# Two cross-attention loops on one set of buffers and counters: the first loop's last items prepare the second layer's first contexts

**Profile.** One profiled execution on the slowest core, in us unless ns is written; L12 is line 12 of the kernel. 1 busy time (PEld: TensorE's weight loads), 2 busy tenths in 40 slices (PEclk: granted clock), 3 DMA queues, 4 the chain that ended last, 5 costly groups with the idle time before them and its releaser, 6 DMA issues. The chain is left out here.

```text
span 1832.4 us, 56969 instructions
## 1 busy us (share of the span) xinstructions
PE 1684.8 (92%) x20868; PEld 1353.2 (74%) x20868; DVE 1324.7 (72%) x3011; ACT 1135.2 (62%) x1485; POOL 628.4 (34%) x577
## 2 busy tenths in 40 slices
PE   4688779999999999999998689999999999999994
PEld 4544447878888888888887468888888888888874
DVE  3566477878888888888874567777777777777746
ACT  1255555666666666666664556666666666666651
POOL 1377554545555555555540211111111111111103
PEclk9899989999999999999999889999999999999987
DMA  3000045565555555555652366666666666666620
GB/s 92 1 1 0 1 107 131 135 131 137 138 138 139 138 138 138 139 138 140 139 109 50 91 138 141 139 138 138 138 138 140 138 139 138 138 138 141 130 54 21
DMA packets 92241, 206.97 MB, mean 113 GB/s; under 512 B 53532, under 2 KB 59452, under 8 KB 92156
## 3 DMA queue, kind: packets, MB, share of 16 engines
q1 hardware_dynamic: 90188, 204.85, 50.4%
q10 hardware_dynamic: 1968, 0.96, 0.2%
HBM read 51.83 MB, written 0.92 MB: 29 GB/s over the span
## 5 line engine op out<-in xcount | busy, mean ns | idle before, releaser
L987 DVE TENSOR_REDUCE c_part_max<-ps 128x1 f32<-128x500 f32 x1344 | 827.9, 670 | 239.4 <-PE ps L1100 230.0
L1020 ACT ACTIVATE c_probs<-ps 125x896 f32<-125x896 f32 x768 | 700.8, 917 | 222.4 <-PE ps L1124 141.0
L1124 PEld LDWEIGHTS ps<-c_q_op,c_k_op 103*125 103x125 f32 x3072 | 430.3, 190 | 154.6 <-issue 66.3
L1124 PE MATMUL ps<-c_q_op,c_k_op 103*125 103x224 f32 x3072 | 482.3, 287 | 28.5 <-issue 12.8
L1100 PE MATMUL ps<-c_k_hi,c_q_blk 128*128 128x500 f32 x1344 | 502.6, 444 | 5.0 <-DVE c_k_lo L978 2.8
L936 POOL TENSOR_TENSOR c_q_op<-c_q_parts,quad_mask 96x224 fp32r<-96x224 f32 x256 | 135.3, 558 | 892.7 <-DMA c_q_parts<-oT_all 703.2
L1140 PE MATMUL ps<-c_probs,c_v_op 125*32 125x168 f32 (+1 forms) x12288 | 327.0, 263 | 0.0
L1140 PEld LDWEIGHTS ps<-c_probs,c_v_op 125*32 125x32 f32 x12288 | 286.4, 111 | 44.0 <-ACT c_probs L1020 14.8
L1100 PEld LDWEIGHTS ps<-c_k_hi,c_q_blk 128*128 128x128 f32 x1344 | 225.9, 190 | 79.3 <-DVE c_part_max L987 52.6
L1081 PE MATMUL ps<-c_ctxT,wk 128*128 128x500 f32 x384 | 199.2, 604 | 0.5 <-ACT c_ctxT L1027 0.5
L1112 PE MATMUL ps<-wv,c_ctxT 128*125 128x128 f32 x1536 | 193.5, 276 | 0.0
(11 more groups left out here) (139 smaller groups left out, 1354.2 us busy)
## 6 DMA issues: line engine op xcount, KB each, us to landing
c_k_op<-c_k_hi SPq DMA_DIRECT2D x512, 187.5 KB, 5.4
c_raw<-in_ctx_dram SPq DMA_DIRECT2D x64, 750.0 KB
c_k_op<-c_k_lo SPq DMA_DIRECT2D x256, 187.5 KB, 5.4
c_q_parts<-q_hi SPq DMA_DIRECT2D x512, 7.0 KB, 4.1
c_q_parts<-oT_all SPq DMA_DIRECT2D x256, 7.0 KB, 2.9
x_all<-in_x_dram SPq DMA_DIRECT2D x1, 896.0 KB, 6.3
out_dram<-p_yb SPq DMA_DIRECT2D x8, 112.0 KB, 1.8
w<-in_L_xattn_ff_w_dram ACTq DMA_DIRECT2D x1, 256.0 KB, 6.7
```

What stands on the lines that cost most here:

```text
L987: nc.vector.tensor_reduce(part_max[:, i // 3, i % 3:i % 3 + 1], ps[:, 4 + i % 3, 0:JB], AX.X, ALU.max).then_inc(m["max_done"], 1)
L1020: nc.scalar.activation(probs[(NT * u + n) % NB][:, :].rearrange("p (a n) -> p a n", a=2), ps[0:JP, 2 * k:2 * k + 2, 0:2 * GT], ACT.Exp).th ...
L1124: mm = nc.tensor.matmul(ps[0:JP, 2 * k + g // 2, GT * (g % 2):GT * (g % 2) + GT], k_op[u][:, g, JP * n:JP * n + JP], q_op[u][:, g, :, :].r ...
```

**Old kernel.**

| | before |
|---|---|
| time, median of 3 runs | 1834.23 us (1829.28 to 1836.32) |
| profiled execution: its time, its span | 1834.17 us, 1832.4 us |
| mean granted TensorE clock | 0.971 |
| PE busy | 1684.8 us (92%) |
| PE weight loads busy | 1353.2 us (74%) |
| DVE busy | 1324.7 us (72%) |
| ACT busy | 1135.2 us (62%) |
| POOL busy | 628.4 us (34%) |
| DMA | 206.97 MB, mean 113 GB/s |

**Reference program.**

```python
# layer 0 (32 items, 56 tokens, 16 heads of 8)
result = tgt + self_attention(layernorm(tgt))            # causal
xq, xs = layernorm(result), layernorm(src)               # src = ctx_1024 [32, 1500, 128]
k2, v2 = split(xs @ ed_wkv)
result = result + softmax(xq @ ed_wq . k2 * scale) . v2 @ ed_wproj + ed_bproj
result = result + relu(layernorm(tgt) @ ff_w1 + ff_b1) @ ff_w2 + ff_b2
# layer 1, on x = result; k = v = ctx_1024, not normalised
q_, k_, v_ = x @ Wq + bq, k @ Wk + bk, v @ Wv + bv
out = softmax(q_ . k_ / sqrt(8)) . v_ @ Wo + bo
return layernorm(x + out) * ln_g + ln_b
```

**Change tried.** The buffers of the cross loops are allocated once, and both loops count items on one set of semaphores: layer 0 has items 0 to 31, layer 1 has items 32 to 63. The last two items of layer 0 get the kinds "leave" and "bridge". Item 30 ("leave") transposes the raw context of item 32 and projects the first two thirds of its keys with layer 1's weights. Item 31 ("bridge") projects the last third, copies these keys into `k_op`, projects the values of item 32 and transposes the context of item 33. The two contexts are loaded during the last items of layer 0. The prologue of layer 1 keeps the copies and the masking of the queries, the 21 row maxima of item 32 and two key projections of item 33; its memsets, its rows of ones, its first transposes, keys, values and key copies go. The first context of layer 0 is normalised in place by VectorE inside self-attention, two tiles in each of its last six steps, and no longer at the head of the cross loop.

```diff
@@ build
             with ExitStack() as own:
                 before_cross(nc, s, own, ps, x, ctx, mask, w, c0)
+            with ExitStack() as loops:
+                t = cross_buffers(nc, loops)
+                with ExitStack() as own:
+                    cross_attention(nc, s, own, ps, ctx, 0, c0, t)
+                with ExitStack() as own:
+                    after_cross(nc, s, own, ps, 0, out)
+                with ExitStack() as own:
+                    cross_attention(nc, s, own, ps, ctx, 1, c0, t)
             with ExitStack() as own:
-                cross_attention(nc, s, own, ps, ctx, 0, c0)
...
+                after_cross(nc, s, own, ps, 1, out)
+def normalise_context(nc, dve, c0, tiles):
+    raw, mv, rstd, m = c0["raw"][0], c0["mv"][0], c0["rstd"][0], c0["m"]
+    if tiles[0] == 0:
+        dve.wait_ge(m["rstd_done"], 1)
+    for n in tiles:
+        xh = nc.vector.tensor_scalar(raw[:, n, :], raw[:, n, :], mv[:, n, 0:1], rstd[:, n:n + 1], ALU.subtract, ALU.mult)
+    if tiles[-1] == NT - 1:
+        xh.then_inc(m["normed"], 1)
@@ self_attention, vector_step
         if has(-2):
             normalise(dve, p - 2, u)
+        if isinstance(p, int) and p >= NP - 4:
+            normalise_context(nc, dve, c0, range(2 * (p - NP + 4), 2 * (p - NP + 4) + 2))
@@ cross_attention
+    FIRST, LAST = B * layer, B * layer + B - 1
+    m = c0["m"]
...
+    def second(q):
+        return layer == 1 or isinstance(q, int) and q >= B
+    def source_ready(q, u):
+        return loaded(q, u) if second(q) else (m["normed"], q + 1)
+    def weights(q):
+        return (s["wk1"], s["wv1"]) if second(q) else (s["wk0"], s["wv0"])
...
     def tensor_step(pe, b, u, first, kind):
-        prepare, ahead = kind != "last", kind == "full"
+        prepare, ahead = kind != "last", kind not in ("no context", "last")
         def maxima(count):
-            if prepare:
+            if prepare and kind != "bridge":
...
-        if ahead:
+        if ahead and kind != "bridge":
             project_keys(pe, b + 2, 0, u, False)
...
     def kind_of(b):
-        return "last" if b == B - 1 else "no context" if b == B - 2 else "full"
+        if layer == 0:
+            return "bridge" if b == LAST else "leave" if b == LAST - 1 else "full"
+        return "last" if b == LAST else "no context" if b == LAST - 1 else "full"
@@ SyncE
+            copy_queries(sp, FIRST, 0, layer == 0)
+            if layer == 0:
+                sp.wait_ge(m["transposed"], 2)
+                load(sp, 2, 0)
+                copy_keys(sp, 0, 0, True)
+            copy_queries(sp, FIRST + 1, 1, layer == 0)
             if layer == 1:
-                load(sp, 0, 0)
-                load(sp, 1, 1)
...
+                load_after_transposes(sp, FIRST + 2, 0)
+                load_after_transposes(sp, FIRST + 3, 1)
...
+                if layer == 0 and b >= LAST - 2 and b < LAST:
+                    sp.wait_ge(m["normed"], b + 2)
+                    load(sp, b + 3, 1 - b % 2)
@@ ScalarE
-            ones_of_keys(act, 0)
-            read_ctxT(act, 0, 0, 0)
...
+            if layer == 0:
+                ones_of_keys(act, 0)
+                read_ctxT(act, 0, 0, 0)
...
@@ TensorE
-            transpose_ctx(pe, 0, 0, 0, (0, 0), True)
...
+            if layer == 0:
+                transpose_ctx(pe, 0, 0, 0, (0, 0), True)
+                transpose_ctx(pe, 0, 0, 1, (1, 1), True)
+                for a in range(3):
+                    project_keys(pe, 0, a, 0, True)
             for i in range(NM):
-                score_for_max(pe, 0, 0, i)
-                if i == 2:
+                score_for_max(pe, FIRST, 0, i)
+                if layer == 0 and i == 2:
                     project_values(pe, 0, 0, (2, 0), False)
...
```

More of the change, by code:

```diff
@@ L94, in build @@
                 before_cross(nc, s, own, ps, x, ctx, mask, w, c0)
-            with ExitStack() as own:
-                cross_attention(nc, s, own, ps, ctx, 0, c0)
[L97 to L102, removed]
+            with ExitStack() as loops:
[6 more added lines that the diff above has]
+                    cross_attention(nc, s, own, ps, ctx, 1, c0, t)
+            with ExitStack() as own:
+                after_cross(nc, s, own, ps, 1, out)
 def before_cross(nc, s, own, ps, x, ctx, mask, w, c0):
@@ L829, in _, with cross_buffers @@
             run_steps(pe, tensor_step, -3, (2, NP - 4), NP + 2, NP)
-def cross_attention(nc, s, own, ps, ctx, layer, c0):
+def cross_buffers(nc, own):
     def sb(name, shape, dt=F32):
[L844 to L864, removed]
@@ new lines, in sb, with two @@
+        return own.enter_context(nc.sbuf_tensor(f"c_{name}", shape, dt))
+    def two(name, shape, dt=F32):
+        return [sb(f"{name}{u}", shape, dt) for u in range(2)]
+    return {"ctxT": sb("ctxT", [C, J]), "k_hi": sb("k_hi", [C, J], F32R), "k_lo": sb("k_lo", [C, J], F32R),
+            "k_op": two("k_op", [KROWS, G, J], F32R), "v_op": two("v_op", [JP, NT, VW]),
+            "q_blk": two("q_blk", [C, H, T], F32R), "q_parts": two("q_parts", [96, G, T]),
+            "q_op": two("q_op", [KROWS, G, GH, T], F32R), "part_max": sb("part_max", [128, SM, 3]),
+            "negmax": sb("negmax", [128, SM]), "probs": [sb(f"probs{u}", [JP, HT]) for u in range(NB)]}
@@ new lines, in cross_attention @@
+def cross_attention(nc, s, own, ps, ctx, layer, c0, t):
+    raw, stats, mv, ve, rstd = c0["raw"], c0["stats"], c0["mv"], c0["ve"], c0["rstd"]
+    xhat = raw if layer == 1 else [own.enter_context(nc.sbuf_tensor(f"c_xhat{u}", [JP, NT, C], F32)) for u in range(2)]
+    ctxT, k_hi, k_lo, k_op, v_op = t["ctxT"], t["k_hi"], t["k_lo"], t["k_op"], t["v_op"]
+    q_blk, q_parts, q_op = t["q_blk"], t["q_parts"], t["q_op"]
+    part_max, negmax, probs = t["part_max"], t["negmax"], t["probs"]
+    FIRST, LAST = B * layer, B * layer + B - 1
+    m = c0["m"]
@@ L874, in queries_copied, with key_bias @@
         return m[f"q_copied{u}"], CPY // 2 * (q - u) + CPY
-    source_ready = (lambda q, u: (m["normed"], q + 1)) if layer == 0 else loaded
+    def second(q):
[4 more added lines that the diff above has]
+        return (s["wk1"], s["wv1"]) if second(q) else (s["wk0"], s["wv0"])
+    def key_bias(q):
+        return s["cols"][:, BK:BK + 1] if second(q) else s["kv_bias"][:, 0:1]
     PROLOGUE_SLOTS, ITEM_SLOTS = 6, 16
@@ L889, in tile_slot @@
     def tile_slot(b, n, kind):
-        if kind == "full":
+        if kind in ("full", "leave", "bridge"):
             return slot(b, TILE_SLOT[n]), TILE_SLOT[n] % 2
@@ L898, in load @@
     def load(sp, q, u):
-        load_context(nc, sp, ctx, raw[u], q, m[f"loaded{u}"])
+        load_context(nc, sp, ctx, raw[u], q - B if second(q) else q, m[f"loaded{u}"])
     def copy_keys(sp, q, u, first):
@@ L916, in copy_queries @@
             for g in range(G):
-                rows = src[32 * g:32 * g + 32, bass.ds(q * T, T)]
+                rows = src[32 * g:32 * g + 32, bass.ds((q - FIRST) * T, T)]
                 sp.dma_start(q_parts[u][32 * part:32 * part + 32, g, :],
@@ L924, in block_queries @@
             pool.wait_ge(m["max_scored"], NM * (q - 1))
-        qT = s["q_hi"][:, bass.ds(q * T, T)].bitcast(F32)
+        qT = s["q_hi"][:, bass.ds((q - FIRST) * T, T)].bitcast(F32)
         nc.gpsimd.tensor_tensor(q_blk[u][:, :, :], qT.unsqueeze(1).to_broadcast([C, H, T]),
@@ L941, in ones_of_values @@
         nc.gpsimd.memset(v_op[u][:, :, :], 1.0).then_inc(m["value_ones"], 1)
[L943 to L949, removed]
     def normalise(pool, q, u, first):
@@ L978, in low_keys @@
         nc.vector.scalar_tensor_tensor(out=k_lo[:, JB * a:JB * a + JB], in0=ps[:, 4 + a, 0:JB],
-                                       scalar=k_bias, in1=k_hi[:, JB * a:JB * a + JB].bitcast(F32),
+                                       scalar=key_bias(q), in1=k_hi[:, JB * a:JB * a + JB].bitcast(F32),
                                        op0=ALU.add, op1=ALU.subtract).then_inc(m["k_lo_done"], 1)
@@ L1010, in read_sums @@
         dve.wait_ge(m["summed"], NT * (b + 1))
-        nc.vector.tensor_copy(s["oT_all"][:, :, bass.ds(b * T, T)],
+        nc.vector.tensor_copy(s["oT_all"][:, :, bass.ds((b - FIRST) * T, T)],
                               ps[:, 7, 0:GT].rearrange("p (k t) -> p k t", t=T)).then_inc(m["sums_read"], 1)
@@ L1035, in high_keys @@
             act.wait_ge(m["copied"], CPY * q)
-        nc.scalar.activation(k_hi[:, JB * a:JB * a + JB], ps[:, 4 + a, 0:JB], ACT.Identity, bias=k_bias
+        nc.scalar.activation(k_hi[:, JB * a:JB * a + JB], ps[:, 4 + a, 0:JB], ACT.Identity, bias=key_bias(q)
                              ).then_inc(m["k_hi_done"], 1)
@@ L1065, in transpose_ctx @@
             pe.wait_ge(*source_ready(q, u))
+        rows = raw if second(q) or isinstance(q, int) and q == 0 else xhat
         for n in range(8 * part, 8 + 4 * part):
-            mm = nc.tensor.transpose(ps[:, 2 * k + n // 4 - 2 * part, JP * (n % 4):JP * (n % 4) + JP], xhat[u][:, n, :],
```

(127 more changed lines are left out.)

**Forecast.** TensorE was taken to fill both loops' steady items, a chain of waits to set the time at the seams, where the change acts. Terms: 21 + 2.7 - 5 - 1 - 1, about 17 us saved, giving 1817 us, range 1809 to 1826.

**Effect.** The kernel now needs 0.6% less time.

| | before | after |
|---|---|---|
| time, median | 1831.24 us (1827.47 to 1836.32) | 1819.92 us (1816.53 to 1829.41) |
| ratio, 95% interval | | 0.994, 0.992 to 0.9961 |
| profiled execution: its time, its span | 1834.17 us, 1832.4 us | 1829.41 us, 1826.9 us |

The change made the kernel 11.3 us faster, 0.6%; 17 us were forecast. In a second set of runs, taken for the experiments, it was 6.9 us or 0.4% (1826.64 us before, 19 runs; 1819.72 after, 10 runs): the kernel after gave the same time in both sets, the kernel before did not. The profiled execution of after is the slowest of its six, so the table of steps further down has further traces of both kernels.

A forecast was written before the change was run, and what follows sets the result against it.

The forecast's parts named there:

- The shorter prologue of the second loop: Layer 1's prologue: keys and copies are there beforehand, so the first score comes near 1041.5 instead of 1062.59, 21 us earlier.
- The work moved into items 30 and 31: End of layer 0's loop: moved projections and transposes partly fill TensorE's idle time; charged 3.5 us (item 31) and 1.5 (item 30).
- two context loads [...] meet the next keys' copies on the DMA queues: I charge 1: First item of layer 1: two context loads, issued behind all query copies, meet the next keys' copies; 1 us lost.
- The early normalisation: First seam: ScalarE's 2.66 us idle wait for the transposes goes; normalising inside self-attention gives back about 1 us.
- The rival, layer 1's items lengthened by the shared buffers and counts: Layer 1's TensorE-bound items each 0.8 us longer, 26 us lost, ending at 1843 us; chance of slower 0.03.

**Why the prediction was right, and which term was mis-sized.**

The main cause of the outcome: between the two loops the change saves some 16 us up to the second loop's second item, since the keys of the loop's first item are projected and copied while the first loop still runs; and 9 to 14 us of that are given back one item later, where the key copies of item 33 run against two context loads. From the maxima of item 31 (the last of the first loop) to those of item 34 (the third of the second loop) the kernel before took 128.4, 129.2 and 128.3 us in three traces, the changed one 121.9 and 125.7, and 122.4 with only the early normalisation taken back. With the two loads issued ahead of the second item's query copies, and nothing else edited, it took 113.3 us, and the whole kernel 1807.53 us in place of 1819.72 (the kernel before, in the same set of runs: 1826.64).

- **The shorter prologue of the second loop, 21 us from the loop's begin to its first score: right, a little high.** Before, the loop began at 1024.79 and scored at 1062.59, 37.8 us later; after, it began at 1029.36 and scored at 1047.46, 18.1 us later. That is 19.7 us; in the two other traces of before the score came after 36.6 and 34.9 us, which leaves 18.5 and 16.8. Left out were the two key projections of item 33 that stand between the maxima and the first score; in this stretch (1044 to 1052 us) the granted clock was 0.61 of full speed, so mostly 1.2 GHz, after 15 us at 0.52 in which TensorE had been busy for 12.26.
- **The work moved into items 30 and 31, 5 us: right.** Item 31 had TensorE busy for 20.74 us of a 24 us stretch (16.53 of 21 before). Its last sums came 23.8 us after its row of maxima was written (1002.69 less 978.92) instead of 20.0 (998.52 less 978.54), and 25.4 us in another trace of the changed kernel; item 30 took 0.2 us more. That is 4 to 6 us. The working was low where the charge was not: by the prices of the old prologue (12 transposes 2.76 us, 16 value projections 1.91, six key projections 3.27) item 31 got 6.7 us of new work, where the prediction had "some 5".
- **The mis-sized term: "two context loads [...] meet the next keys' copies on the DMA queues: I charge 1".** The step from item 33 to item 34 took 32.1 and 36.7 us instead of 22.8, so 9 to 14 us should have been charged. TensorE stood still for 7.76 us in one trace and 11.55 in another. That it is the meeting with the loads, and not the shortness of the first item, the moved loads show: with the key copies issued as long after the loop's begin as ever (22.9 us), the wait went away. The length of the wait follows the distance between the issue of the loads and that of the copies: 11.55 us at a distance of 5.9, 9.00 at 7.3 (with only the early normalisation taken back), 7.76 at 7.7, none at 14.7. The trace of before had the price at hand: there the key copies of the loop's first item, issued 5.1 us behind the last of three context loads, kept ScalarE waiting for 12.47 us. The prediction counted the end of that wait as a gain and did not ask whether the next copies would meet the loads that follow.
- **The Trainium skill, "DMA: Bandwidth & Descriptors", section "Issuing engines are not separate DMA queues",** says that DMAs end up on the same 16 engines and interleave there, whichever engine issued them. No run here shows the part on the issuing engines, since SyncE issues all of these transfers; what the packets of loads and copies did side by side stands in the last section.
- **The early normalisation, 2.7 us less 1: no gain that can be measured.** With it put back the kernel took 1819.44 us against 1819.72. ScalarE's 2.66 us wait for the transposes does go, but the chain that sets the first rows of maxima then runs over the query copies and GpSimd's normalisation of the next context: TensorE waits 1.30 us for that and VectorE 2.44 us behind it (0.23 and 0.33 with the normalisation put back), and the rows come 28.7 and 30.3 us after the loop's begin, against 28.7, 28.4 and 27.9 before.
- **The rival, layer 1's items lengthened by the shared buffers and counts: it did not come.** 29 items of that loop took 662.0 us before and 662.0 in three of the four traces with shared buffers (663.9 in the first, whose long steps did not come again).

The predicted 1817 us was near, and the time lies in the range, but that is in part luck. The forecast gain of 17 us was 11.3, and 6.9 in a second set with 19 runs of the kernel before and 10 of the changed one; the parts above, as measured, leave 2.6 to 7.3 us between the loops, and no gain shows elsewhere. The forecast was taken from 1834.23 us, the median of three runs, and 19 later runs of the same kernel have 1826.64: from there the same sum would have ended near 1810, 10 us below what the changed kernel takes. The 0.6% of the first set is just above the 0.5% on which the prediction put a chance of 0.87, the 0.4% of the second below it. The main effect was foreseen, with its place and size; what was not foreseen is that most of it is given back.

What stays open: the first six items of the first loop took 139.4 to 146.7 us before and 140.4 to 144.6 after; which of these waits the change shifts was not settled. Nor was it why the kernel before differs by 4.6 us between the two sets, or what sets the distance between the loads and the key copies (5.9 to 7.7 us without any edit at this place).

**What to carry to other kernels.**

When a wait on a transfer goes, look at what the freed time pulls together on the DMA engines: the transfers that follow start at other distances, and here 9 to 14 of some 16 us went back into a collision one item later. The order of issue on one queue is then worth as much as the change itself: two loads moved ahead of twelve small copies brought 12.2 us, more than the 6.9 us of the change in the same set of runs. And a wait of one engine is worth its length only if no other chain, here query copies and GpSimd, ends soon after it.

**What the runs showed of the hardware.**

The two context loads alone keep the mean DMA share at three tenths; the trace's record of single DMA packets has 5.0 packets of a load under way on the mean (1047 to 1052 us), each of 6144 bytes and 0.234 us. The key copies alone have 16.1 packets of 6000 bytes under way (the kernel with the moved loads, 1049 to 1058 us), as many as there are DMA engines. Where both run (1054.5 to 1062 us) there are 5.1 of the loads and 11.1 of the copies, and the median packet of a load takes 0.56 us instead of 0.234. When the loads are through, 5.0 packets of the copies are under way (1067 to 1071 us), and the copies end 9.5 us after the share has fallen. It reads as if the loads filled five of the sixteen engines, and the copies' part on these five came only behind them; but the records don't name the engine of a packet, so this is inferred.

The waits follow from one distance, that between the issue of a load and of the key copies behind it. Ahead of item 33 it is told above. Ahead of item 1 the kernel before waited 4.36 us at a distance of 2.90, 1.44 at 3.75 and 1.30 at 3.85. So single waits of the same unedited kernel differed by 3 to 4 us from one execution to the next, as much as two of the terms of the prediction.
